# Two units' probabilities transposed together: a grouped-query cross-attention and FFN kernel on one core

## The diff under test

The change has five parts. (1) P is transposed in pairs: in every second step TensorE transposes two units in a row into banks 3 and 4, and VectorE copies both banks by one 128x1024 instruction; `pb`, `nmx`, `sums` and `rinv` become six deep, and the fifth and sixth `pb` lie in the room of `ct_raw`. (2) In the last ten unit steps and the drain this copy stands ahead of the other VectorE work of its step, elsewhere behind it. (3) In step 32, the first without scores, TensorE makes two O parts (token block 1, first half of the columns) ahead of the transposes; they are left out after the drain. (4) The first context block and K/V columns are loaded, split and multiplied in quarters of the contraction; one transfer and one instruction of each engine take all four K/V column tiles. (5) 34 transposes of the identity run on TensorE as soon as it is built, into PSUM bank 7.

```diff
@@ -34,9 +34,13 @@
 YN = NB * NH
 STEPS = UNITS + 5
 
+PBS = 6
+
 COL_STEP = {5: 0, 6: 5, 7: 9, 8: 32, 9: 33}
 ROW_STEP = {0: 1, 1: 13, 2: 17, 3: 21}
 KB_DMAS = 12 * 16
+
+WARM = 34
 
 
 
@@ -121,7 +125,7 @@
         kc_h = at("kc_h", [P, 2, TOK], F32R, o_kc)
         kc_l = at("kc_l", [P, 2, TOK], F32R, o_kc + 4096)
         vc = at("vc", [P, NB, 2 * P], F32, o_vc)
-        pb = at("pb", [P, 4, HALF], F32, o_pb)
+        pb = [at(f"pb{n}", [P, HALF], F32, o_pb + n * 2048 if n < 4 else o_vp + (n - 4) * 2048) for n in range(PBS)]
         xn = at("xn", [P, 2, D], F32, o_pb)
         wl_raw = at("wl_raw", [P, D], F32, o_kc)
         kn = at("kn", [P, 2, 2 * P], F32, o_kn)
@@ -149,9 +153,9 @@
             return at(name, shape, F32, offset)
 
         ident = small("ident", [P, P])
-        nmx = small("nmx", [P, 4, 4])
-        sums = small("sums", [P, 4, 4])
-        rinv = small("rinv", [P, 4, 4])
+        nmx = small("nmx", [P, PBS, 4])
+        sums = small("sums", [P, PBS, 4])
+        rinv = small("rinv", [P, PBS, 4])
         st = small("st", [P, 2, 12])
         mv = small("mv", [P, NB, 2])
         ve = small("ve", [P, NB])
@@ -221,8 +225,8 @@
         wc_in = [sem("wc_in0"), sem("wc_in1")]
         wr_in = sem("wr_in")
         wo_in = [sem("wo_in0"), sem("wo_in1"), sem("wo_in2")]
-        kv_in = [[sem(f"kv_in{i}_{h}") for h in range(2)] for i in range(NKV)]
-        ct_first = sem("ct_first")
+        kv_in = [sem(f"kv_in{q}") for q in range(4)]
+        ct_first = [sem(f"ct_first{q}") for q in range(3)]
         ct_in = [sem("ct_in0"), sem("ct_in1")]
         x1_in = sem("x1_in")
         first_in = [sem(f"first_in{t}") for t in range(NB)]
@@ -642,11 +646,11 @@
             sp.sem_inc(ha_out, 1)
             sp.sem_inc(hb_out, 1)
             sp.sem_inc(hs_out, 1)
-            for h in range(2):
-                cols = slice(h * HALF, (h + 1) * HALF)
-                sp.dma_start(ct_raw[:, 0, cols], ctx_t[0, :, cols]).then_inc(ct_in[0] if h else ct_first, 16)
-                for i in range(NKV if h else 2):
-                    sp.dma_start(kv_raw[:, i, cols], wc[NQ + i, :, cols]).then_inc(kv_in[i][h], 16)
+            for q in range(4):
+                cols = slice(q * 2 * P, (q + 1) * 2 * P)
+                if q > 0:
+                    sp.dma_start(ct_raw[:, 0, cols], ctx_t[0, :, cols]).then_inc(ct_in[0] if q == 3 else ct_first[q], 16)
+                sp.dma_start(kv_raw[:, :, cols], wc[NQ:NQ + NKV, :, cols].rearrange("c p n -> p c n")).then_inc(kv_in[q], 16)
 
             def load_first(t):
 
@@ -703,8 +707,8 @@
                 for n in range(UNITS):
 
                     pool.wait_ge(inverted, g * UNITS + (n + 1))
-                    p = pb[:, n % 4, :].rearrange("p (j k) -> p j k", j=4)
-                    r = bass.AP(rinv, (n % 4) * 4, [[16, P], [1, 4], [0, P]])
+                    p = pb[n % PBS][:, :].rearrange("p (j k) -> p j k", j=4)
+                    r = bass.AP(rinv, n % PBS * 4, [[4 * PBS, P], [1, 4], [0, P]])
                     nc.gpsimd.tensor_tensor(p, p, r, ALU.mult).then_inc(normed, 1)
                 if not last:
                     for t in range(NB):
@@ -903,12 +907,12 @@
 
             def exps(g, n):
                 act.wait_ge(maxed, g * UNITS + (n + 1))
-                if n >= 4:
-                    act.wait_ge(pt_done, g * UNITS + (n - 3))
+                if n >= PBS:
+                    act.wait_ge(pt_done, g * UNITS + (n - PBS + 1))
                 for j in range(4):
-                    ins = nc.scalar.activation(pb[:, n % 4, j * P:(j + 1) * P], ps[:, n % 3, j * P:(j + 1) * P],
-                                               ACT.Exp, bias=nmx[:, n % 4, j:j + 1],
-                                               accum_out=sums[:, n % 4, j:j + 1])
+                    ins = nc.scalar.activation(pb[n % PBS][:, j * P:(j + 1) * P], ps[:, n % 3, j * P:(j + 1) * P],
+                                               ACT.Exp, bias=nmx[:, n % PBS, j:j + 1],
+                                               accum_out=sums[:, n % PBS, j:j + 1])
                 ins.then_inc(exped, 1)
 
             def o_out(g, r):
@@ -1086,17 +1090,15 @@
                 return (fraw[par][:, 0, 0:HALF], fs[:, 1, :], fs[:, 0, :], fraw[par][:, 0, HALF:D],
                         fs[:, 2, :], fs[:, 3, :], fraw[par][:, 1, HALF:D])[j]
 
-            for i in (2, 3):
-                act.dma_start(kv_raw[:, i, 0:HALF], wc[NQ + i, :, 0:HALF]).then_inc(kv_in[i][0], 16)
-            for h in range(2):
-                ks, cols = slice(4 * h, 4 * h + 4), slice(h * HALF, (h + 1) * HALF)
-                act.wait_ge(ct_in[0] if h else ct_first, 16)
-                copy(ct_h[:, 0, ks, :], ct_raw[:, 0, cols].rearrange("p (k m) -> p k m", k=4)
-                     ).then_inc(ct_hi if h else first_hi, 1)
-                for i in range(NKV):
-                    act.wait_ge(kv_in[i][h], 16)
-                    copy(wc_h[:, i, ks, :], kv_raw[:, i, cols].rearrange("p (k m) -> p k m", k=4)
-                         ).then_inc(wc_hi if h else first_hi, 1)
+            act.dma_start(ct_raw[:, 0, 0:2 * P], ctx_t[0, :, 0:2 * P]).then_inc(ct_first[0], 16)
+            for q in range(4):
+                ks, cols = slice(2 * q, 2 * q + 2), slice(q * 2 * P, (q + 1) * 2 * P)
+                act.wait_ge(ct_in[0] if q == 3 else ct_first[q], 16)
+                copy(ct_h[:, 0, ks, :], ct_raw[:, 0, cols].rearrange("p (k m) -> p k m", k=2)
+                     ).then_inc(ct_hi if q == 3 else first_hi, 1)
+                act.wait_ge(kv_in[q], 16)
+                copy(wc_h[:, :, ks, :].rearrange("p c k m -> p c (k m)"), kv_raw[:, :, cols]
+                     ).then_inc(wc_hi if q == 3 else first_hi, NKV if q == 3 else 1)
             split_ct(0, 1)
             kv_out(0, 0)
             split_ct(0, 2)
@@ -1208,20 +1210,19 @@
 
             def row_max(g, n):
                 dve.wait_ge(s_done, g * UNITS + (n + 1))
-                nc.vector.tensor_reduce(nmx[:, n % 4, :], ps[:, n % 3, :].rearrange("p (j k) -> p j k", j=4),
+                nc.vector.tensor_reduce(nmx[:, n % PBS, :], ps[:, n % 3, :].rearrange("p (j k) -> p j k", j=4),
                                         AX_X, ALU.max, negate=True).then_inc(maxed, 1)
 
             def invert(g, n):
                 dve.wait_ge(exped, g * UNITS + (n + 1))
-                nc.vector.reciprocal(rinv[:, n % 4, :], sums[:, n % 4, :]).then_inc(inverted, 1)
-
-            def pt_out(g, n):
-                m, gi = n // 2, n % 2
-                dve.wait_ge(pt_done, g * UNITS + (n + 1))
-                if n >= 8:
-                    dve.wait_ge(pv_done, g * FOURS + (n // 4 - 1))
-                nc.vector.tensor_copy(pt[:, m % 4, :, gi * P:(gi + 1) * P],
-                     ps[:, 3 + n % 2, :].rearrange("p (j q) -> p j q", j=4)).then_inc(pt_ready, 1)
+                nc.vector.reciprocal(rinv[:, n % PBS, :], sums[:, n % PBS, :]).then_inc(inverted, 1)
+
+            def pt_out(g, m):
+                dve.wait_ge(pt_done, g * UNITS + (2 * m + 2))
+                if m >= 4:
+                    dve.wait_ge(pv_done, g * FOURS + (m // 2 - 1))
+                nc.vector.tensor_copy(pt[:, m % 4, :, :].rearrange("p j (g q) -> p j g q", g=2),
+                                      ps[:, 3:5, :].rearrange("p g (j q) -> p j g q", j=4)).then_inc(pt_ready, 1)
 
             def o_out(g, r):
                 k, b = r // 2, r % 2 * 2
@@ -1302,6 +1303,8 @@
                     if 1 <= n < UNITS + 1:
                         invert(g, n - 1)
 
+                    if UNITS - 10 <= n < UNITS + 4 and n % 2 == 0:
+                        pt_out(g, n // 2 - 2)
                     if n % 4 == 3 and n < UNITS - 8:
                         q_out(g, n // 4 + 2)
                     for i in COL_STEP:
@@ -1312,8 +1315,8 @@
                             split_wr(g, i)
                     if n >= 9 and n % 4 == 1:
                         o_out(g, (n - 9) // 4)
-                    if 3 <= n < UNITS + 3:
-                        pt_out(g, n - 3)
+                    if 4 <= n < UNITS - 10 and n % 2 == 0:
+                        pt_out(g, n // 2 - 2)
                 if last:
                     dve.wait_ge(rs2, 1)
                     dve.wait_ge(xa_in, 16)
@@ -1497,15 +1500,14 @@
 
             nc.vector.memset(st[:, 0, :], 0.0).then_inc(comb, 10)
             dve.wait_ge(comb, 10)
-            for h in range(2):
-                ks, cols = slice(4 * h, 4 * h + 4), slice(h * HALF, (h + 1) * HALF)
-                dve.wait_ge(ct_hi if h else first_hi, 1)
-                minus(ct_l[:, 0, ks, :], ct_raw[:, 0, cols].rearrange("p (k m) -> p k m", k=4),
-                      ct_h[:, 0, ks, :]).then_inc(ct_lo if h else first_lo, 1)
-                for i in range(NKV):
-                    dve.wait_ge(wc_hi if h else first_hi, i + (1 if h else 2))
-                    minus(wc_l[:, i, ks, :], kv_raw[:, i, cols].rearrange("p (k m) -> p k m", k=4),
```

(34 more changed lines are left out.)

## The program it belongs to

```python
def attention(queries, keys, values, Wq, Wk, Wv, Wo):
    q = (queries @ Wq).reshape(b, s, 8, 4, 32)
    k = (keys @ Wk).reshape(b, s, 8, 32)
    v = (values @ Wv).reshape(b, s, 8, 32)
    scores = einsum('bqhgd,bkhd->bhgqk', q, k) / sqrt(32)
    attn = softmax(scores, axis=-1)
    return einsum('bhgqk,bkhd->bqhgd', attn, v).reshape(b, s, 1024) @ Wo

def ffn(x, W_gate, W_up, W_down):
    return silu(x @ W_gate.T) * (x @ W_up.T) @ W_down.T

x = x + tanh(g_xattn) * attention(layernorm(x), ctx, ctx, Wq, Wk, Wv, Wo)
x = x + tanh(g_ffn) * ffn(layernorm(x), W_gate, W_up, W_down)
```

## The kernel as it stood

| | before |
|---|---|
| median of 3 runs | 1912.34 us (1910.35 to 1914.34) |
| the profiled execution | 1911.33 us, its span 1909.5 us |
| TensorE matmuls busy | 1886.4 us (99%), 9312 instructions |
| VectorE busy | 1247.8 us (65%) |
| ScalarE busy | 821.4 us (43%) |
| GpSimd busy | 849.1 us (44%) |
| TensorE busy in 100 to 140 us, the end of a body | 37.91 of 40 us |
| TensorE's first matmul | starts at 9.59 us |
| granted TensorE clock, whole run and first 20 us | 1.00, 1.00 |

### Its profile

How to read it: one execution, slowest core, us unless ns; L and a number is a source line. 1 busy time by engine, 2 the same in 40 slices (tenths; PEclk the granted TensorE clock), 3 DMA queues, 4 the chain that set the end, 5 groups by cost and what they waited for, 6 DMA issues and landing times.

```text
span 1909.5 us, 27301 instructions
## 1 busy us (share of the span) xinstructions
PE 1886.4 (99%) x9312; PEld 1553.1 (81%) x9312; DVE 1247.8 (65%) x1718; ACT 821.4 (43%) x1949; POOL 849.1 (44%) x632
## 2 busy tenths in 40 slices
PE   7999999999999999999999999999999999999999
PEld 6878878877887888888888888888888888888887
DVE  7878787797787865555554677665555555546565
ACT  5763682684485433333332344443333333324333
POOL 1330340241144688888888411116666766640000
PEclk9999999999999999999999999999999999999999
DMA  5235216225325243545355876752332233267665
GB/s 209 88 121 182 97 51 253 97 73 199 128 62 199 106 162 134 187 148 192 132 187 193 295 241 212 244 188 79 110 110 91 102 110 109 88 205 251 216 225 182
DMA packets 125947, 298.76 MB, mean 156 GB/s; under 512 B 12704, under 2 KB 21920, under 8 KB 120480
## 3 DMA queue, kind: packets, MB, share of 16 engines
q1 hardware_dynamic: 125568, 297.06, 45.6%
q10 hardware_dynamic: 288, 0.52, 0.1%
HBM read 221.25 MB, written 71.57 MB: 153 GB/s over the span
## 4 chain that ended last, share of the span: by engine, by line
PE 81%; DVE 6%; ACT 6%; issue 3%; DMA 2%; POOL 2%; SPq 0%; POOLq 0%; DVEq 0%; ACTq 0%
PE ps L1591 26%; PE ps L1593 26%; PE ps L1592 26%; ACT pb L909 3%; DVE nmx L1211 1%; DVE pt L1223 1%; PE ps L1641 1%; DVE qo_l L1192 1%; DVE qo_h L1192 1%; ACT wr_h L860 1%; PE ps L1652 1%; PE ps L1689 1%; DMA raw<-ws 1%; PE ps L1809 1%; DVE wc_l L1160 1%
## 5 line engine op out<-in xcount | busy, mean ns | idle before, releaser
L1591 PE MATMUL ps<-xop_h,w_h 128*128 128x512 f32 x1208 | 471.8, 391 | 0.0
L1593 PE MATMUL ps<-xop_h,w_l 128*128 128x512 f32 x1208 | 470.1, 389 | 0.0
L1592 PE MATMUL ps<-xop_l,w_h 128*128 128x512 f32 x1208 | 470.0, 389 | 0.0
L1160 DVE TENSOR_TENSOR bl<-raw,bh 128x1024 fp32r<-128x1024 f32 x154 | 199.0, 1300 | 142.0 <-ACT bh L860 141.8
L1593 PEld LDWEIGHTS ps<-xop_h,w_l 128*128 128x128 f32 x1208 | 226.7, 188 | 47.1
L1591 PEld LDWEIGHTS ps<-xop_h,w_h 128*128 128x128 f32 x1208 | 226.8, 188 | 46.6 <-DVE cc L1403 0.3
L1592 PEld LDWEIGHTS ps<-xop_l,w_h 128*128 128x128 f32 x1208 | 226.8, 188 | 46.4
L860 ACT ACTIVATE bh<-raw 128x1024 fp32r<-128x1024 f32 x154 | 163.2, 1061 | 223.6 <-PE ps L1593 198.5
L1160 DVE TENSOR_TENSOR w_l<-fraw,w_h 128x512 fp32r<-128x512 f32 x130 | 136.1, 1048 | 185.8 <-ACT w_h L860 185.8
L1591 PE MATMUL ps<-bh 128*128 128x512 f32 x616 | 242.9, 394 | 0.3 <-DVE bl L1160 0.3
L1593 PE MATMUL ps<-bh,bl 128*128 128x512 f32 x616 | 240.2, 390 | 0.0
(11 more groups left out here) (156 smaller groups left out, 3413.9 us busy)
## 6 DMA issues: line engine op xcount, KB each, us to landing
fraw<-in_wf SPq DMA_DIRECT2D x42, 1024.0 KB, 5.1
raw<-hs SPq DMA_DIRECT2D x154, 256.0 KB, 3.1
hs<-hsum SPq DMA_DIRECT2D x22, 1280.0 KB, 5.8
raw<-ws SPq DMA_DIRECT2D x110, 256.0 KB, 3.9
wc_raw<-in_wc SPq DMA_DIRECT2D x44, 512.0 KB, 4.6
dw<-in_wd SPq DMA_DIRECT2D x11, 1024.0 KB, 7.8
hs<-hb SPq DMA_DIRECT2D x44, 256.0 KB, 2.0
raw<-in_wd SPq DMA_DIRECT2D x44, 256.0 KB, 3.8
```

The costliest lines, as they stand in the source:

```text
L1160: return nc.vector.tensor_tensor(out, whole, hi.bitcast(F32), ALU.subtract)
L1591: pe.matmul(out, w_hi_, m_h, start=first, stop=False, skip_group_check=goes_on)
L1592: pe.matmul(out, w_hi_, m_l, start=False, stop=False, skip_group_check=goes_on)
L1593: return pe.matmul(out, w_lo_, m_h, start=False, stop=last, skip_group_check=goes_on)
```

## Forecast, written ahead of the run

TensorE, busy 99% of the span, was taken to bound the kernel. Gains of 3.7 + 3 + 5.8 + 1.6 = 14 us, less 2 us for shorter waits that may follow, gave 1900 us, range 1894 to 1907 us.

## Measured

The kernel needs nearly the same time, 0.45% less.

The kernel after took 1902.63 us (median of 5 runs, 1902.01 to 1906.73) beside 1912.23 us (5 runs, 1910.35 to 1914.34) for the kernel before: a ratio of 0.9955, with a 95% interval of 0.9943 to 0.9968. It is 9.6 us faster, 2.6 us over the forecast of 1900 us and within the range.

The account below looks back on a forecast made before the run.

Parts of the forecast that it names:

- the drain: End of each attention body: two O parts fill TensorE's wait for normalised P, gaining all 3.7 us in four bodies.
- the copy: TensorE's waits for VectorE's copy of P: transposing in pairs every second step leaves more slack, gaining 3 of 4.7 us.
- fewer changes between transposes and products: Attention bodies: pairing removes 64 of 128 changes from transposes to products, about 0.09 us each, gaining 5.8 us.
- the start: Kernel start: kv(0, 1), needing the second context block, can start near 15.7 us instead of 17.3, gaining 1.6 us.
- 2 us for follow-on waits: TensorE overall: 2 us taken off the summed gain, as each wait removed may be followed by a shorter one.
- The risk that was named: Attention pairs: late double copy stops TensorE 0.3 us in each of 64 pairs, 19 us, giving 1919 us; chance of slower 0.04.

## Review

### Why the prediction was right, and which of its steps failed

**The outcome and its main cause.** A stall is measured here by distances of starts: how much later a transpose starts behind the instruction ahead of it than the usual 0.11 or 0.12 us. P are the probabilities, an O part is a part of the output product, a split is VectorE's subtraction that makes a low part, and the drain is the end of a body, whose steps have no scores. The change made the kernel 9.6 us faster (1902.63 against 1912.23 us). The main cause is that TensorE no longer stands still ahead of the transposes of P late in each of the four attention bodies. These stalls were 2.8 us in a body and are 0.37 us now: 9.6 of the 11.0 us by which the attention ends sooner (612.11 against 623.09 us). Two edits bring nearly all of it. With the sooner copy alone the kernel before took 1908.52 us (4.2 us less than its 1912.74 us), with the two O parts in the drain alone 1907.74 us (5.0 us less). Taken back from the kernel after, they cost 4.5 us (1907.11 us) and 3.5 us (1906.07 us). The transposing in pairs, which names the change, is worth 1.5 us by the medians and 1.75 us at the end of the attention, and the new start 0.5 us.

**Right: the drain.** The forecast was that two O parts, needed anyway, fill the wait for normalised P, all 3.7 us of it. The stall was 1.08 us in a body, 4.3 us in all, and it is gone.

**Right in mechanism, too small in size: the copy.** The forecast took 3 of the 4.7 us of waits for the copy of P, and credited them to the slack of pairs. The stalls were three in a body, 1.7 us together and 6.8 us in all, since each also hides about 0.16 us under the modelled end of the record before it (the one of 0.20 us stands in no list of waits); 5.3 us of them are gone. And it is the copy's place ahead of the splits that removes them: in pairs, but with the copy behind the splits, a stall of 1.2 us is back in each body and the kernel took 1907.11 us.

**Wrong: 5.8 us from fewer changes between transposes and products.** The step read that a product behind transposes delays its follower by 0.09 us, and multiplied by 64. It looked at one side of the change alone: the product behind the transposes itself was left out. That product starts 0.03 us after the last transpose, where another transpose would start 0.11 us after it, and that gives the 0.09 us back: a unit costs 0.44 us alone and 0.88 us in a pair of two. With the pairs undone the kernel took 1904.14 us, 1.5 us more and not 5.8, and its trace shows where they come from: a wait of TensorE for the Q split, 3.0 us in four bodies, that pairs avoid, against the 1.5 us of late transposes that the kernel with pairs keeps.

**Wrong in size: the start.** The forecast saw that the second context block sets the start, and gave 1.6 us. It is 0.6 us in the two traces and 0.5 us by the medians with the old start put back (1903.11 us), where the intervals overlap widely. The rows of the kernel after, first ScalarE's, then VectorE's, then TensorE's timeline:

```profile
13.99 1.06 ACT L864 ACTIVATE ct_h<-ct_raw 128x1024 fp32r<-128x1024 f32 x1 [1.44 <-DMA ct_raw<-in_ctx_t]
```

```profile
15.35 1.17 DVE L1162 TENSOR_TENSOR ct_l<-ct_raw,ct_h 128x1024 fp32r<-128x1024 f32 x1
```

```profile
16.57 0.50 PE L1593 MATMUL ps<-wc_h,ct_h 128*128 128x512 f32 x1 [0.97 <-DVE ct_l L1162]
```

The block was split from 13.99 us on, 0.7 us later than before, and its low part was ready only at 16.5 us, so the second product began at 16.57 us, where 15.7 had been forecast and 17.33 measured before. VectorE began that low part 0.3 us after its high part was ready (ScalarE's row ends at 15.05 us), behind other work. The first product ended 1.9 us sooner (its last part starts at 15.20 us, before at 17.10 us), which only made a longer wait.

**Missed: what is given back.** The forecast took off 2 us for follow-on waits without naming one. There is one: where the FFN begins, TensorE waits for operands that depend on a chain of GpSimd's sums, partly fed by VectorE. From the last normalisation of P to the end of that chain it is 45.7 us in the kernel before (596.64 to 642.34 us), 45.6 us in the kernel after (586.62 to 632.19 us) and 45.5 to 45.8 us in all eight traces, while TensorE, with two O parts fewer behind the drain, arrived 0.9 us sooner relative to it. The wait grew from 1.0 to 1.9 us. The normalisation of the last P and the end of the chain (four sums in one row) in the kernel after, timeline of GpSimd:

```profile
586.62 1.04 POOL L712 TENSOR_TENSOR pb<-pb,rinv 128x512 f32<-128x512 f32 x1 [0.62 <-DVE rinv L1218]
...
626.16 6.03 POOL L739 TENSOR_TENSOR t<-xa,t 128x512 f32<-128x512 f32 x4
```

With the O parts put back behind the drain the wait is 1.0 us again, and of 5.1 us lost in the attention only 3.5 us show at the end; this wait is 0.9 us of the difference.

**Where luck came in.** The sum came out near because errors cancel: 5.8 us that did not exist and 1.0 us too much at the start, against 2.3 us too little at the copy, 0.6 us too little in the drain and 0.8 us of small distances that no term held. The 2 us taken off stand against 1.4 us given back.

**The risk that was named did not come.** A late double copy could have stopped TensorE for 0.3 us in each of 64 pairs. Between 60 and 600 us the kernel after shows no wait of TensorE at all; by distances two pairs in a body come 0.12 and 0.25 us late.

**Open.** 1.4 us lie between the 11.0 us of the attention and the 9.6 us of the whole; 0.9 us is the wait above. The rest lies in the FFN, whose waits for transferred operands differ from trace to trace (0.3 us in the kernel before; up to 2.4 us in the others, none in one). Why they differ was not tried. Nor was the warm-up tried without the quarters, or the six buffers alone.

### What to carry to other kernels

Price a change of instruction order by the distance between starts over the whole group, from the instruction ahead of it to the one behind, and not by one slow gap in it: here a gap of 0.09 us was given back on its other side. On an engine that works in order, put the small copy that the bottleneck waits for ahead of bulk work that nobody needs yet, and fill a drain with independent products that are due anyway; each was worth 3.5 to 5 us here. Then ask which chain of another engine runs at a fixed length to the next stage: work moved from behind the drain into it gave back 0.9 us there.

### What the runs showed of the hardware

**A VectorE subtraction that meets a GpSimd multiplication takes longer.** The same Wo split (two inputs in SBUF, 128x1024) took 1.22 us with GpSimd idle, 1.61 us where a GpSimd instruction still ran for 0.53 us of it, and 1.82 us where it ran for 0.74 us. The rows of the kernel before, VectorE's and GpSimd's timeline:

```profile
108.62 1.82 DVE L1160 TENSOR_TENSOR wr_l<-wr_raw,wr_h 128x1024 fp32r<-128x1024 f32 x1 [0.38 <-ACT wr_h L860]
```

```profile
108.32 1.04 POOL L708 TENSOR_TENSOR pb<-pb,rinv 128x512 f32<-128x512 f32 x1 [1.24 <-DVE rinv L1216]
```

and the kernel after, VectorE's and GpSimd's for the overlap of 0.53 us, then VectorE's where GpSimd was idle (from 107.97 to 110.06 us):

```profile
97.06 1.61 DVE L1162 TENSOR_TENSOR wr_l<-wr_raw,wr_h 128x1024 fp32r<-128x1024 f32 x1 [0.59 <-ACT wr_h L864]
```

```profile
96.55 1.04 POOL L712 TENSOR_TENSOR pb<-pb,rinv 128x512 f32<-128x512 f32 x1 [0.80 <-DVE rinv L1218]
```

```profile
108.09 1.22 DVE L1162 TENSOR_TENSOR wr_l<-wr_raw,wr_h 128x1024 fp32r<-128x1024 f32 x1
```

If the split could only begin when GpSimd ended (109.36 us), it would end at 110.58 us; it ended at 110.44 us. The Trainium skill, "SBUF — State Buffer", section "SBUF: two separate sides", says that a VectorE instruction with two SBUF inputs and a GpSimd instruction that reads SBUF take turns, and that the one which comes later is blocked entirely. This case's traces agree to 0.15 us, in the other order too: in the kernel before a split that began at 58.74 us, 0.10 us ahead of GpSimd's multiplication, took its 1.23 us, and the multiplication took 2.02 us instead of 1.04. The 0.60 us by which 1.82 exceeds 1.22 were a part of the stall ahead of the transposes: the copy stood behind this split.

**TensorE's clock fell behind some long stalls.** The profiled execution of the kernel after has two stretches at a granted clock of 0.5, which is 1.2 GHz. Windows of that kernel (stretch, length, busy us and count of each engine, then granted clock, DMA share, GB/s):

```profile
100.00:140.00 40.00, 39.91 (x284) 31.44 (x283) 28.12 (x47) 25.84 (x115) 14.56 (x14) 1.00 0.33 117
634.93:638.30 3.37, 3.37 (x13) 2.59 (x12) 1.35 (x2) 1.68 (x3) 0.00 (x0) 0.50 0.01 2
1082.00:1085.50 3.50, 3.50 (x10) 2.72 (x9) 1.96 (x2) 0.00 (x0) 0.00 (x0) 0.51 0.91 322
```

Each begins 0.6 to 1.4 us after TensorE resumed from a stall, of 1.86 us at 634.29 us and of 2.19 us at 1080.65 us. Products come 0.43 us apart in them instead of 0.23, so each costs about 1.7 us, 3.4 us together; that is most of what sets this execution (1906.73 us) apart from the median. A stall does not always bring it: two other kernels stood still for 1.83 and 1.86 us at the same place and kept the full clock, one stood for 1.89 us and lost it. The Trainium skill, "TensorE: Matmul & The Clock Gate", section "HAM oscillation — how this bites in real kernels", tells of a clock that falls when the array waits for data between groups of products. These rows agree in kind; the waits of the page's example are about 3 to 5 us, the stalls here 1.86 and 2.19 us.

**Transposes alone raised the clock.** The 34 warm-up transposes of the kernel after were all that TensorE ran until 7.87 us. Windows of their line alone (stretch, length, busy and count of matmuls, of weight loads, then clock, DMA share, GB/s):

```profile
2.00:4.00 2.00, 2.00 (x11) 2.00 (x10) 1.00 0.90 296
4.00:6.00 2.00, 2.00 (x12) 2.00 (x11) 1.00 0.99 328
...
7.00:8.00 1.00, 1.00 (x11) 0.87 (x8) 1.00 1.04 349
```

Their pace rose from 5 or 6 in a microsecond to 11 (the clock column says 1.00 throughout, so here the pace tells and the column does not). The products of `kv(0, 0)` behind them ran 0.23 us apart from the second on, where they did not wait. The column misses the slow pace in the first 20 us of the kernel before, too: it says 1.00 there, but the products came 0.43 us apart up to 14.0 us, the pace of the stretches at 0.5 above, and 0.23 us apart from 14.4 us on. The Trainium skill, "TensorE: Matmul & The Clock Gate", "Part 4: PE-mode transpose", says that the full clock does not engage for transposes in transpose mode; on these float32 transposes with an identity it did (2.4 GHz by the pace); whether they run in that mode the trace does not show.
